# Expert routing from raw rows, with centred gate weights and logits made as tokens by experts

### What is the reference?

```python
def reference(x, ctx_512, ...):
    x = x + _L0_xattn_ref(ctx_512, _layernorm(x, axis=-1), ...)
    x = x + _L0_ffn_ref(_layernorm(x, axis=-1), ...)
    x = x + _L1_xattn_ref(_layernorm(x, axis=-1), ctx_512, ...)
    x = x + _L1_ffn_ref(_layernorm(x, axis=-1), ...)
    return x                                        # x: 4 x 512 x 512

def _layernorm(x, axis=-1, eps=1e-05):
    m = jnp.mean(x, axis=axis, keepdims=True)
    v = jnp.var(x, axis=axis, keepdims=True)
    return (x - m) / jnp.sqrt(v + eps)

def _L0_ffn_ref(x, gate_w, gate_proj, up_proj, down_proj):   # 8 experts, top 2
    x_flat = x.reshape(-1, d)                       # 2048 x 512
    router_logits = x_flat @ gate_w.T               # 2048 x 8
    top_w, sel = jax.lax.top_k(router_logits, TOPK)
    top_w = jax.nn.softmax(top_w, axis=-1)
    tok_ids = jnp.arange(n)[:, None]
    tw = jnp.zeros((n, E), dtype=x.dtype).at[tok_ids, sel].add(top_w)
    g = jnp.einsum('nd,efd->enf', x_flat, gate_proj)
    u = jnp.einsum('nd,efd->enf', x_flat, up_proj)
    h = jax.nn.silu(g) * u
    eo = jnp.einsum('enf,edf->end', h, down_proj)
    out = jnp.einsum('end,ne->nd', eo, tw)
    return out.reshape(b, t, d)
```

### Which lines change?

The rows are turned as they are, once a batch's indirect adds have landed, and no longer wait for statistics or `xn`. The mean is taken out through the gate weights: TensorE sums the gate weights over the 512 inputs, VectorE subtracts the mean (`gw_centred`), and a raw row times centred weights is the centred row's product. The deviation is a positive factor for all of a row's logits, so the choice does not need it; it comes in as the scale of the Exp, one instruction a tile. The logits are made with the turned rows as the stationary operand and 8 columns moving, straight as tokens by experts, so the copy of the bank and the turn back fall away. Normalising moves behind the copies of each batch on ScalarE; on GpSimd the last batch's second argument lookup goes ahead of the first deviation, and the other three deviations go behind the last indirect adds. On VectorE the bounds of the flag no longer stand behind the third batch's statistics, the places come right behind the last choice, then the flag, the tokens, and last the softmax weights. `route_again`, which does not run on these data, is changed alike and left out here.

```diff
@@ -193,9 +193,21 @@
...
         self.xn_stored = [sem(f"xn_stored{k}") for k in range(self.XN)]
+
+    def pe_gate_sums(self, pe, ones):
+
+        pe.wait_ge(self.ld_gw, 16)
+        for d in range(DC):
+            ins = pe.matmul(self.GS, ones, self.gw[:, d, :], start=(d == 0), stop=(d == DC - 1))
+        ins.then_inc(self.gw_summed, 1)
+
+    def dve_gate_centre(self, dve):
+        dve.wait_ge(self.gw_summed, 1)
+        dve.scalar_tensor_tensor(out=self.gw_centred[:, :, :], in0=self.GS.unsqueeze(1).broadcast_to([P, DC, E]),
+                                 scalar=-1.0 / D, in1=self.gw[:, :, :], op0=ALU.mult, op1=ALU.add).then_inc(self.gw_ready, 1)
 
@@ -230,18 +242,16 @@
     def act_norm(self, act, t):
         act.wait_ge(self.rstd_ready, 2 * (t // TB) + 2)
         if t >= self.XN:
-            act.wait_ge(self.turned, t - self.XN + 1)
             act.wait_ge(self.xn_stored[t % self.XN], 16 * (t // self.XN))
         act.activation(self.xn[:, t % self.XN, :], self.X[:, t, :], ACT.Identity, bias=self.nmean[:, t:t + 1],
                        scale=self.rstd[:, t:t + 1]).then_inc(self.xn_ready, 1)
 
     def pe_turn(self, pe, t):
         bank = self.turn_banks[t % self.BANKS]
-        pe.wait_ge(self.xn_ready, t + 1)
         if t >= self.BANKS:
             pe.wait_ge(self.x_copied[(t - self.BANKS) // TB], (t - self.BANKS) % TB + 1)
         for d in range(DC):
-            ins = pe.transpose(bank[:, P * d:P * d + P], self.xn[:, t % self.XN, P * d:P * d + P], self.ident[:, :])
+            ins = pe.transpose(bank[:, P * d:P * d + P], self.X[:, t, P * d:P * d + P], self.ident[:, :])
         ins.then_inc(self.turned, 1)
 
     def turned_tile(self, eng, t):
...
 
     def pe_logits(self, pe, c):
-        pe.wait_ge(self.x_copied[c], TB)
         if c == 0:
-            pe.wait_ge(self.ld_gw, 16)
-        if c >= 1:
-            pe.wait_ge(self.lgT_done, c)
-        for d in range(DC):
-            ins = pe.matmul(self.LG[0:E, :], self.gw[:, d, :], self.x_t[c % 2][:, d, :], start=(d == 0),
-                            stop=(d == DC - 1))
-        ins.then_inc(self.lg_done, 1)
-
-    def act_logits(self, act, c):
-        act.wait_ge(self.lg_done, c + 1)
-        if c >= 1:
-            act.wait_ge(self.lt_done, c)
-        act.copy(self.lgT[:, :], self.LG[0:E, :]).then_inc(self.lgT_done, 1)
-
-    def pe_turn_logits(self, pe, c):
-        pe.wait_ge(self.lgT_done, c + 1)
+            pe.wait_ge(self.gw_ready, 1)
         if c >= 2:
             pe.wait_ge(self.lg_made, c - 1)
         for i in range(TB):
-            ins = pe.transpose(self.LT[c % 2][:, E * i:E * i + E], self.lgT[:, P * i:P * i + P], self.ident[0:E, 0:E])
-        ins.then_inc(self.lt_done, 1)
+            pe.wait_ge(self.x_copied[c], i + 1)
+            for d in range(DC):
+                ins = pe.matmul(self.LT[c % 2][:, E * i:E * i + E], self.x_t[c % 2][:, d, P * i:P * i + P],
+                                self.gw_centred[:, d, :], start=(d == 0), stop=(d == DC - 1))
...
@@ -401,9 +398,11 @@
         dve.tensor_tensor(self.ksum[:, c + 1, :], self.ksum[:, c, :], self.some[:, :], ALU.add).then_inc(self.summed, 1)
 
     def act_exp(self, act, c):
-        s = slice(TB * c, TB * c + TB)
         act.wait_ge(self.shifted, c + 1)
-        act.activation(self.ex[:, s, :], self.lg[:, s, :], ACT.Exp).then_inc(self.exped, 1)
+        act.wait_ge(self.lo.rstd_ready, 2 * c + 1)
+        for t in range(TB * c, TB * c + TB):
+            ins = act.activation(self.ex[:, t, :], self.lg[:, t, :], ACT.Exp, scale=self.lo.rstd[:, t:t + 1])
+        ins.then_inc(self.exped, 1)
 
     def pe_count(self, pe, c):
         t0 = TB * c
@@ -427,17 +426,27 @@
             pe.matmul(self.TOT, self.ones[:, :], self.ksum[:, B, :], start=True, stop=True).then_inc(self.counted, 1)
 
     def dve_weights(self, chain):
-        dve, link = chain.eng, chain.link
+        dve, link, rt = chain.eng, chain.link, self.rt
+
+        def per_e(a):
+            return a.unsqueeze(2).broadcast_to([P, T, E])
+
+        for k, at in ((0, self.low), (1, self.high)):
+            dve.tensor_tensor(at[:, :, :], at[:, :, :], per_e(self.pos2[:, :, k]), ALU.is_equal)
         dve.wait_ge(self.exped, B)
         link(dve.tensor_tensor(self.ex[:, :, :], self.keep[:, :, :], self.ex[:, :, :], ALU.mult))
         link(dve.tensor_reduce(self.den[:, :], self.ex[:, :, :], AX.X, ALU.add))
         link(dve.reciprocal(self.den[:, :], self.den[:, :]))
-        dve.tensor_scalar(self.low[:, :, :], self.keep[:, :, :], -BIG, BIG, ALU.mult, ALU.add)
-        link(dve.tensor_tensor(self.tw[:, :, :], self.ex[:, :, :], self.den[:, :].unsqueeze(2).broadcast_to([P, T, E]),
-                               ALU.mult))
+        link(dve.tensor_tensor(self.tw[:, :, :], self.ex[:, :, :], per_e(self.den[:, :]), ALU.mult))
+        for at in (self.low, self.high):
+            ins = dve.tensor_tensor(at[:, :, :], at[:, :, :], self.tw[:, :, :], ALU.mult)
+        link(ins)
+        for k, at in ((0, self.low), (1, self.high)):
+            dve.tensor_reduce(rt["weight"][:, :, k], at[:, :, :], AX.X, ALU.add)
 
     def dve_places(self, chain):
         dve, link, J, H = chain.eng, chain.link, self.J, self.HALF
+        dve.tensor_scalar(self.low[:, :, :], self.keep[:, :, :], -BIG, BIG, ALU.mult, ALU.add)
         dve.wait_ge(self.counted, 1)
         link(dve.tensor_tensor(self.above[:, :, :], self.TOT.unsqueeze(2).broadcast_to([P, E, T]),
                                self.steps[:, :].unsqueeze(1).broadcast_to([P, E, T]), ALU.is_gt))
@@ -493,15 +502,7 @@
 
     def dve_tokens(self, chain):
         dve, link, rt = chain.eng, chain.link, self.rt
-
-        def per_e(a):
-            return a.unsqueeze(2).broadcast_to([P, T, E])
-
         dve.memset(rt["token"][:, REAL:REAL + 1], 0)
-        for k, at in ((0, self.low), (1, self.high)):
-            link(dve.tensor_tensor(at[:, :, :], at[:, :, :], per_e(self.pos2[:, :, k]), ALU.is_equal))
-            link(dve.tensor_tensor(at[:, :, :], at[:, :, :], self.tw[:, :, :], ALU.mult))
-            dve.tensor_reduce(rt["weight"][:, :, k], at[:, :, :], AX.X, ALU.add)
         dve.wait_ge(self.idx_done, 1)
         link(dve.tensor_copy(self.tok_sum[:, :], self.IDX[:, 0:REAL]))
         dve.tensor_tensor(rt["token"][:, 0:REAL], self.tok_sum[:, :], self.IDX[:, REAL:2 * REAL],
@@ -770,13 +773,12 @@
...
                 add_rows(1)
+                second_arg(3)
                 lo.pool_rstd(pool, 0)
-                second_arg(3)
                 add_rows(2)
-                lo.pool_rstd(pool, 1)
                 add_rows(3)
-                lo.pool_rstd(pool, 2)
-                lo.pool_rstd(pool, 3)
+                for c in range(1, B):
+                    lo.pool_rstd(pool, c)
                 rank.pool_gather(pool)
 
             @block.tensor
@@ -821,30 +823,30 @@
                         features(b, m)
 
                 def turn_batch(c):
+                    pe.wait_ge(x_added[c], 16 * TB)
                     for i in range(TB):
                         lo.pe_turn(pe, TB * c + i)
 
                 pe.wait_ge(pool_const, 3)
+                pe.wait_ge(rank.const, rank.CONST)
+                pe.wait_ge(y_made, T - 3)
+                lo.pe_gate_sums(pe, rank.ones[:, :])
                 turn_batch(0)
-                turn_batch(1)
                 pe.wait_ge(y_made, T)
                 lo.pe_logits(pe, 0)
-                lo.pe_turn_logits(pe, 0)
+                turn_batch(1)
                 lo.pe_logits(pe, 1)
-                turn_batch(2)
-                lo.pe_turn_logits(pe, 1)
-                lo.pe_logits(pe, 2)
                 rank.pe_count(pe, 0)
                 pe.wait_ge(bounds_ready, 1)
                 for j in range(4):
                     ins = pe.transpose(BOUNDS[:, P * j:P * j + P], per_part[:, j:j + 1], ident[:, :])
                 ins.then_inc(bounds_turned, 1)
+                turn_batch(2)
+                lo.pe_logits(pe, 2)
+                rank.pe_count(pe, 1)
                 turn_batch(3)
-                lo.pe_turn_logits(pe, 2)
                 lo.pe_logits(pe, 3)
-                rank.pe_count(pe, 1)
                 rank.pe_count(pe, 2)
-                lo.pe_turn_logits(pe, 3)
                 rank.pe_count(pe, 3)
                 rank.pe_index(pe)
 
@@ -882,6 +884,14 @@
                     if t % TB == 0:
                         act.wait_ge(ld_x[t // TB], 16)
                     act.activation(square[:, :], X[:, t, :], ACT.Square, accum_out=msq[:, t:t + 1]).then_inc(squared, 1)
+
+                def copy_batch(c):
+                    for i in range(TB):
+                        lo.act_copy(act, TB * c + i)
+
+                def norm_batch(c):
+                    for i in range(TB):
+                        lo.act_norm(act, TB * c + i)
 
                 def w1_hi(d):
                     act.copy(w_hi[:, 1 + d, :], w_raw[:, 1 + d, :]).then_inc(w_hi_done, 1)
@@ -919,31 +929,20 @@
                     if j < T:
```

(77 more changed lines are left out.)

### What does the profiler show before the change?

How to read it: one execution, slowest core, us unless ns; L and a number is a source line. 1 busy time by engine, 2 the same in 40 slices (tenths; PEclk the granted TensorE clock), 3 DMA queues, 4 the chain that set the end, 5 groups by cost and what they waited for, 6 DMA issues and landing times.

```text
span 1042.0 us, 15078 instructions
## 1 busy us (share of the span) xinstructions
PE 955.7 (92%) x4690; PEld 803.0 (77%) x4690; DVE 644.9 (62%) x1432; ACT 389.9 (37%) x685; POOL 358.1 (34%) x441
## 2 busy tenths in 40 slices
PE   4996719999999999958999999999999999999997
PEld 3883418988988888847788888888888888888885
DVE  7986754442252554565795886867858957665446
ACT  4876234453453543332333332422323324222121
POOL 0457024666566674733041220321311211101120
PEclk8998859999999999978999999999999999999999
DMA  9478119898788865365475334574263642545651
GB/s 336 169 145 223 65 43 346 289 325 305 255 313 309 277 253 162 103 198 156 162 225 179 102 105 158 209 227 131 62 221 127 197 162 81 167 156 163 201 145 57
DMA packets 68945, 195.54 MB, mean 188 GB/s; under 512 B 8176, under 2 KB 8304, under 8 KB 67632
## 3 DMA queue, kind: packets, MB, share of 16 engines
q0 software_dynamic: 41392, 129.78, 39.3%
q1 hardware_dynamic: 27456, 64.60, 17.6%
HBM read 146.38 MB, written 50.60 MB: 189 GB/s over the span
## 4 chain that ended last, share of the span: by engine, by line
PE 69%; DVE 6%; DMA 3%; issue 3%; POOL 2%; ACT 2%; DVEq 0%; ACTq 0%; POOLq 0%
PE ps L78 22%; PE ps L80 22%; PE ps L79 22%; DMA w_scratch<-pre 2%; DMA moe_rows<-xn_scratch,moe_index 2%; POOL dn_w_lo L1584 1%; PE ps L1636 1%; PE ps L1996 1%; PE ps L1664 1%; DVE gu_w_lo L1819 1%; DVE raw L2657 1%; POOL pre L1590 1%; DVE raw L2673 1%; DVE dn_w_hi L1863 0%; ACT gu_w_hi L1737 0%
## 5 line engine op out<-in xcount | busy, mean ns | idle before, releaser
L78 PE MATMUL ps<-f_x_lo,f_w 128*128 128x512 f32 (+1 forms) x524 | 203.3, 388 | 3.3 <-DVE raw L1443 1.8
L80 PE MATMUL ps<-f_x_hi,f_w 128*128 128x512 f32 (+1 forms) x524 | 202.4, 386 | 0.0
L79 PE MATMUL ps<-f_x_hi,f_w 128*128 128x512 f32 (+1 forms) x524 | 202.3, 386 | 0.0
L1437 ACT ACTIVATE moe_rows<-ps 128x512 f32<-128x512 f32 x64 | 38.3, 598 | 221.7 <-PE ps L80 221.7
L1443 DVE TENSOR_TENSOR raw<-moe_rows,ps 128x512 f32<-128x512 f32 x64 | 43.9, 686 | 120.0 <-PE ps L80 112.4
L78 PEld LDWEIGHTS ps<-f_x_lo,f_w 128*128 128x128 f32 x524 | 99.5, 190 | 23.6 <-DVE f_x_lo L2348 2.1
L80 PEld LDWEIGHTS ps<-f_x_hi,f_w 128*128 128x128 f32 x524 | 99.4, 190 | 19.6
L79 PEld LDWEIGHTS ps<-f_x_hi,f_w 128*128 128x128 f32 x524 | 99.6, 190 | 19.2
L78 PE MATMUL ps<-gu_w_lo,m_xT_hi 128*128 (+1 forms) x312 | 105.6, 339 | 8.1 <-issue 5.9
L78 PE MATMUL ps<-f_w,kv_c_hi 128*128 128x512 f32 x256 | 101.8, 398 | 2.3 <-DVE x L2692 2.3
L80 PE MATMUL ps<-gu_w_hi,m_xT_hi 128*128 (+1 forms) x312 | 101.5, 325 | 0.0
(11 more groups left out here) (369 smaller groups left out, 1984.5 us busy)
## 6 DMA issues: line engine op xcount, KB each, us to landing
f_w<-w_scratch POOLq DMA_DIRECT2D x52, 1024.0 KB, 5.7
f_w<-w_scratch POOLq DMA_DIRECT2D x52, 512.0 KB, 5.5
w_scratch<-pre POOLq DMA_DIRECT2D x32, 768.0 KB, 4.9
pre_raw<-in_ffn SPq DMA_DIRECT2D x32, 384.0 KB, 5.6
raw<-in_moe_gu SPq DMA_DIRECT2D x32, 352.0 KB, 4.3
y_scratch<-m_y SPq DMA_DIRECT2D x39, 256.0 KB, 2.8
raw<-in_moe_dn SPq DMA_DIRECT2D x24, 256.0 KB, 4.2
x<-in_x SPq DMA_DIRECT2D x4, 1024.0 KB, 12.1
```

Source lines behind the costliest of these rows:

```text
L78: eng.matmul(out, lhs_hi, rhs_lo, start=start, stop=False)
L79: eng.matmul(out, lhs_lo, rhs_hi, start=False, stop=False)
L80: return eng.matmul(out, lhs_hi, rhs_hi, start=False, stop=stop)
L1437: act.activation(sg[:, k % 2, :], self.gate_bank(n, r), ACT.Silu).then_inc(self.silu, 1)
```

### How long did it take before?

| what | value |
|---|---|
| time, median of 3 runs (lowest to highest) | 1051.38 us (1048.82 to 1054.84) |
| the profiled execution: time, span | 1043.7 us, 1042.0 us |
| PE busy (share of the span) | 955.7 us (92%) |
| DVE, ACT, POOL busy | 644.9, 389.9, 358.1 us |
| 82 to 104 us: PE, DVE, ACT, POOL busy | 13.61, 13.36, 13.29, 15.56 us; DMA share 0.95 |
| 104 to 131 us: the same | 19.08, 21.17, 7.16, 1.44 us; DMA share 0.17 |
| 131 to 160 us: the same | 7.82, 14.88, 9.91, 5.59 us; DMA share 0.26 |
| 160 to 180 us: the same | 18.25, 8.82, 9.25, 9.00 us; DMA share 0.99 |

### What happened to the run time?

Change in run time: -0.45%.

The changed kernel takes 1047.69 us (median of 20 runs, 1042.56 to 1053.81), the kernel before 1051.42 us (20 runs, 1048.82 to 1056.64); the ratio is 0.9955, 95% interval 0.994 to 0.9971. By the ratio that is 4.7 us faster, where 12 were forecast; 1047.69 lies outside the range of 1033 to 1047. Both traces are of quick executions: the one after is the 1042.56 us run, the shortest of its 20, and the one before, 1043.7 us, is shorter than all 20 timed runs of its kernel.

A forecast was written before the change was run, and what follows sets the result against it. One serial chain through all engines between first stage and experts was taken as the bound. Places 15 us earlier, less about 2 us for weights and 0.5 for the flag, net about 12: 1039.5 us, range 1033 to 1047.

The forecast's parts named there:

- what bounds the kernel: Between first stage and experts, one serial chain through all engines bounds the kernel; shortening it shortens the kernel if transfers stay.
- the wait for statistics and normalising leaves the chain: In the last batch's routing, normalising, turning, copying and the turn back, some 17 us, were to leave the chain.
- the 17 us or so that were to go: Last batch, from its rows' landing to its logits: some 17 us through normalising, turning, copying and the turn back.
- 2 to 3 were said: The last indirect add, issued at 97.56 before, was to come some 2 to 3 us earlier without the deviations between.
- VectorE would be the limit: In the routing, VectorE sets the time; the last batch's logits are done near 107 us, when the second statistics end.
- The sum for VectorE: VectorE from 88.6: bounds 3.1, three terms of 6.2 for choices and statistics, count 2.4; places at about 113, 15 us earlier.
- The way to a slower kernel that was named: Last batch's ScalarE copies, behind the second batch's normalising, and late landing hold logits near 122: 1054 us; slower given 0.05.
- 2.5 us given back at the end: At the block's end, softmax weights behind the tokens cost about 2 us, the flag some 0.5 us.

### Why was the prediction wrong?

Forecast were 1039.5 us, 12 us gained, with the places (the first step of the table that follows the last count) 15 us earlier. Measured are 1047.69 us, 4.7 us gained by the ratio, with the places 7.3 us earlier in the trace.

**Main cause.** The change takes normalising and turning back off the chain, but puts 32 matmuls of 8 columns a batch on TensorE, each with a load of 128 by 128 weights: 3.8 to 3.9 us a batch at the full clock, and 6.8 us where the clock stood at half. These stand in one line with the turnings and the counts of all batches. TensorE became the limit of the routing: it was busy 4.00 of every 4 us from 88 to 116 us. Shown by the run that only rounded these logits' operands to fp32r, so that 16 matmuls a batch do: 1.9 to 2.2 us a batch, the places at 114.74 in place of 120.65 us, and a ratio to the kernel before of 0.9868 (0.9834 to 0.9903), 12.8 us faster at the median, where the change as it stands has 0.9955. In that run the clock fell as well (turnings of 3.25 and 3.44 us), so the gain did not need the clock to hold: a shorter line was enough.

**Right: what bounds the kernel.** A serial chain through the routing does. A delay put ahead of the places moved them by 9.3 us, and the time by 10.1 us, give or take 3. So the lead of the routing is the gain of the kernel, as far as this can tell.

**Right: that the wait for statistics and normalising leaves the chain.** Too much was counted with it: of the 17 us or so that were to go, turning, copying and the logits stay, 7.6 us in the trace from the last turn (107.47) to the last logits (115.06). The 7.68 us that VectorE idled for the third batch are gone, and the last logits reach VectorE at 115.06 us in the traced run, 122.31 before. The last indirect add is issued 2.2 us earlier (95.40, 97.56 before); 2 to 3 were said.

**Wrong: that VectorE would be the limit, with turn, copy and logits of the last batch done near 107 us.** This is the step that failed, and it mis-sized TensorE's part: it let some 4.5 us pass between the landing of the last rows and the last logits, and counted nothing for the batches ahead in TensorE's own order. Measured, the last turn started at 107.47 us, right behind the second batch's count, and took 3.65 us, the logits 4.11. The sum for VectorE, which put the places at 113, was near: with the logits' operands in fp32r they came at 114.74, with a start 1.3 us later and 1.35 us of waiting left. The columns that move are no guide to the new logits: the old form's 8 matmuls of 512 columns took 3.60 us a batch, the new form's 32 of 8 columns, a sixteenth of the columns, 3.90 us at the full clock, which is 122 ns for each. The Trainium skill, "TensorE: Matmul & The Clock Gate", section "LDWEIGHTS (loading the stationary operand)", gives a load's time in ns as its columns divided by 1.2, whatever its rows: 107 ns for 128 columns, and an estimate by it is 32 x 107 ns = 3.4 us a batch. The trace agrees in kind at the full clock (122 ns for a load with its matmul), but at half clock the rows of a run that differed in TensorE's order alone show 6.84 / 32 = 214 ns, and the measurement decides.

**Not foreseen: the clock.** At the end of each batch's straight logits or just behind, the granted clock fell to 0.50 in the trace of the change, and the turning and the count that followed took 3.4 to 3.65 and about 2.3 us, where the kernel before took 2.05 and 1.2 at 1.00. With the logits alone put back to 512 columns the clock stayed at 1.00 to the end of the third count, so the straight form causes the fall; yet that kernel took 1049.05 us, as the waits for ScalarE's copies, the copy out and the turn back came again. Summing the rows at full clock (three turns 2.0, three logits 3.8, two counts 1.2, and 0.6 for the bounds: 20.4 us from 88.4) puts the last logits near 108.8 at best, in place of 115.06, so about 6 us would be the clock's. That part is argued: in no trace did the clock stay up with the straight fp32 logits. Spare matmuls between them did not hold it (0.50 for the whole last batch).

**The way to a slower kernel that was named did not come.** The last batch's copies on ScalarE, behind the second batch's normalising, were feared to hold the logits near 122 us. In the traced run ScalarE was through with that batch's normalising and Exp at 106.1, and then stood idle for 2.51 us until TensorE had turned a tile.

**Wrong: 2.5 us given back at the end.** The softmax weights behind the tokens were to cost 2 us, and the flag ahead of the tokens 0.5. They cost next to nothing: from places to tokens it is 12.04 us, 11.92 before; VectorE ends at 135.9, GpSimd's first gather is issued by 135.3, and the next block's first gather starts at 141.67, 6.8 us earlier than before (148.50), the whole lead of the first.

**The sum.** The traced execution leads by 6.8 us at the first gather, the medians by 3.7 and the ratio by 4.7, and the two traced executions differ by only 1.1 us (1043.7 and 1042.56). What follows that gather is the same code in every run here; it took 901.0 us in the trace before, 906.6 in the trace of the change and 907.3 to 913.1 in the five other traces. Why the trace before has the shortest is not known, and by these spreads a trace's total decides nothing within some us. Two other traces, of kernels that are the same up to the third batch's logits (one with the delay ahead of the places, one with TensorE's order changed), have these at 108.04 and 108.09 us, 105.52 in the trace of the change; 0.9 and 0.6 us of that was there when VectorE began the weight sums, and which of the 32 matmuls fall into half clock differs from run to run (the first batch's logits took 5.56 us in the trace with the delay, 3.90 in that of the change). With the last logits at 117.55, as in the one with the delay, the lead is 122.31 - 117.55 = 4.8 us, near the 4.7 measured. That this is what spreads the changed kernel's runs over 11 us (before: 8) fits, and was not tested; the part behind the gather spreads as much.

### What carries over to other kernels?

Count a matmul with a narrow moving operand by its weight loads, and add up each engine's own line in program order before calling another engine the limit: a form that saves a copy and a turn can cost as much in loads. Look also at the granted clock that the rest of the line will run at: the form with 512 columns kept it at 1.00 here, the form with 8 did not. Fewer matmuls for the same product, here by fp32r operands, were worth 9 us, (0.9955 - 0.9868) x 1052, where a precision of that kind is allowed. The old form of the logits with fp32r operands was not run, so which form is better in that type is open.

### What did the runs show of the hardware?

The granted clock fell to half although TensorE's records fill the time (4.00 of 4 us busy from 88 to 116 us in the trace of the change): at the end of 32 matmuls of 8 columns or just behind, most of it weight load (PEld 4.00 of 4 in the windows from 92 and from 104 us, in which it fell). There it came back near the end of the next batch's 16 turnings of 128 columns or just behind them. That is no rule: with TensorE's order changed, the last batch's turning took 3.65 us at 0.50 and its logits 6.83 us at 0.50. In the run with 8 matmuls of 512 columns for the same product it held 1.00 through idle times of up to 1.72 us, and fell behind one of 2.86 us.

Loads slow down with the clock: 32 of them with their matmuls took 3.90 us at 1.00 and 6.84 us at 0.50. One load of 128 by 128 weights is recorded with 186 to 192 ns at 1.00 and 333 at 0.50 (they overlap), one of the old form's 128 by 8 weights with 85 to 90 ns. One change of the operands' type, fp32 to fp32r, halved the matmuls that are issued (32 to 16 a batch) and, with 8 columns each, their time (3.90 to 1.92 us, both at 1.00).
